# Graph network kernel: three buffer sets in the first phase, index copies two blocks later, six row blocks in the hops

**Profiler page.** The page is one execution under the profiler, slowest core; times in us unless marked ns, Lnnn a source line. Parts: engine busy times, 40 slices in busy tenths (PEclk is TensorE's granted clock), DMA queues, the critical chain, the costliest instruction groups (busy, mean ns, idle before and its releaser), DMA issues.

```text
span 1240.9 us, 21224 instructions
## 1 busy us (share of the span) xinstructions
PE 984.8 (79%) x6411; PEld 686.0 (55%) x6411; DVE 651.4 (52%) x2672; ACT 266.6 (21%) x577; POOL 753.6 (61%) x779
## 2 busy tenths in 40 slices
PE   0786787787787787787879989978898958888976
PEld 0675676676666676665654445545444544444554
DVE  6766776686667675367682212453111354121467
ACT  8232333332232331022230000242000233000001
POOL 5466666566666665666625666664666665666663
PEclk9999999999999999978779999888899989998987
DMA  5222222222222222355535444564444565444565
GB/s 149 61 80 85 82 84 88 78 82 85 85 80 85 80 80 81 97 156 164 169 115 170 133 134 130 154 195 131 128 134 133 155 190 187 135 131 137 159 195 154
DMA packets 69209, 153.61 MB, mean 124 GB/s; under 512 B 15174, under 2 KB 38960, under 8 KB 69138
## 3 DMA queue, kind: packets, MB, share of 16 engines
q0 software_dynamic: 41856, 122.21, 34.4%
q1 hardware_dynamic: 27282, 30.49, 7.5%
HBM read 131.41 MB, written 21.23 MB: 123 GB/s over the span
## 4 chain that ended last, share of the span: by engine, by line
PE 46%; DVE 18%; issue 10%; DVEq 7%; another core or an unknown queue 6%; ACT 1%; DMA 1%; POOL 0%; ACTq 0%
PE psA L1400 16%; PE psA L1302 7%; PE psW L1400 6%; DVEq L870 4%; PE psG L1283 3%; PE psG L1376 3%; PE psH L1376 3%; PE psW L1283 2%; DVE hp L947 2%; DVE A L890 2%; PE psA L1274 2%; DVE hp L1114 2%; DVE hp L944 1%; DVE hp L936 1%
## 5 line engine op out<-in xcount | busy, mean ns | idle before, releaser
L552 POOL DMA_INDIRECT rows<-hp_d,src x360 | 347.8, 966 | 205.9 <-issue 86.3
L504 POOL DMA_INDIRECT rows<-x_in,stage x224 | 220.6, 985 | 145.4 <-ACT stage L595 81.9
L1400 PE MATMUL psA<-A,hp 128*128 128x512 bf16 x900 | 222.2, 392 | 10.4 <-issue 10.4
L1283 PEld LDWEIGHTS psG<-hp,rows 128*128 128x128 f32 x592 | 138.0, 331 | 58.4 <-DVE acc L881 37.8
L1302 PE MATMUL psA<-W,acc 128*128 128x256 f32 x388 | 136.7, 490 | 40.8 <-issue 13.3
L1283 PE MATMUL psG<-hp,rows 128*128 128x32 f32 (+1 forms) x592 | 135.7, 395 | 27.8 <-DVE acc L881 20.5
L591 ACT CAST hp<-psA 128x800 bf16<-128x800 f32 x140 | 115.6, 827 | 180.0 <-DVE A L890 80.6
L1400 PEld LDWEIGHTS psA<-A,hp 128*128 128x128 bf16 x900 | 84.2, 100 | 110.0 <-issue 32.4
L1175 DVE TENSOR_TENSOR acc<-acc,psG 128x128 f32 x90 | 26.0, 288 | 194.1 <-remote 111.5
L1274 PE MATMUL psA<-hp 128*128 128x400 bf16 x280 | 116.8, 521 | 10.5 <-ACT hp L591 10.3
L1302 PEld LDWEIGHTS psA<-W,acc 128*128 128x128 f32 x388 | 86.6, 242 | 59.1 <-issue 30.4
(11 more groups left out here) (192 smaller groups left out, 1432.9 us busy)
## 6 DMA issues: line engine op xcount, KB each, us to landing
hp_d<-hp SPq DMA_DIRECT2D x75, 192.0 KB
rows<-hp_d,src POOLq DMA_INDIRECT x360
rows<-x_in,stage POOLq DMA_INDIRECT x224
x_d<-ring SPq DMA_DIRECT2D x25, 128.0 KB
ring<-x_d SPq DMA_DIRECT2D x25, 128.0 KB
ring<-x_in SPq DMA_DIRECT2D x24, 128.0 KB
out<-ring SPq DMA_DIRECT2D x24, 128.0 KB
W<-x_in,stage POOLq DMA_INDIRECT x72
```

What stands on the lines that cost most here:

```text
L504: pool.indirect_dma_start(row_slot(p, k), None, x, bass.IndirectOffsetOnAxis(ap=stage[:, at:at + 1], axis=0)).then_inc(S[0]["landed"][p][b ...
L552: pool.indirect_dma_start(rows[:, k, :], None, hp_d[(f - 1) % 2], bass.IndirectOffsetOnAxis(ap=column, axis=0)).then_inc(r["landed"][k // ...
L1283: last = mm(share(0, b)[:, h, 0:width], row_slot(p, k)[:, h * P:(h + 1) * P], hot_w[p][:, k, 0:width], start=k == slots[0], stop=k == slot ...
L1400: last = mm(psD(g, h), hp[:, t, part, h * P:(h + 1) * P], A[:, t, g * GC:(g + 1) * GC], start=t == 0 and part == 0, stop=t == NT - 1 and p ...
```

**Old kernel.**

| what | value |
|---|---|
| median of 3 runs | 1241.02 us (1239.78 to 1241.8) |
| profiled execution, its own time | 1242.69 us |
| span of the profiled execution | 1240.9 us |
| PE (matmul) busy | 984.8 us, 79% |
| DVE (VectorE) busy | 651.4 us, 52% |
| POOL (GpSimd) busy | 753.6 us, 61% |
| ACT (ScalarE) busy | 266.6 us, 21% |
| mean granted TensorE clock | 0.939 |

**Task.**

```python
def L0(h, sym_norm, W, b, src, dst):
    msg = (h @ W)[src] * sym_norm[:, None]
    agg = segment_sum(msg, dst, 3125)
    return relu(agg + b)

def L1(x, W, b, src, dst):                 # W: 3 x 256 x 256
    h = x
    for i in range(3):
        h = h * out_norm[:, None]          # max(out degree, 1) ** -0.5
        h = segment_sum(h[src], dst, N)
        h = h * in_norm[:, None]           # max(in degree, 1) ** -0.5
        h = h @ W[i] + b[i]
        if i < 2: h = relu(h)
    return h

x = layernorm(x + L0(x, edge_weight, W0, b0, src, dst))
x = layernorm(x + L1(x, W1, b1, src, dst))
```

**Change tried.** The looped units of the first phase get a third buffer set (rows in `ring`, one more set of one-hots and unit tables), and run in groups of three: unit 0, then 12 groups. The build covers whole groups, so with targets below 1536 reaching into unit 34 it takes units 35 and 36 too, and their targets are summed 32 columns wide and no longer 64. ScalarE's copies of indices for the unit `SETS` later are issued two blocks behind its evacuations. The 12 late units keep two sets. In the hops six row blocks are used in turn, and a gather waits for the block six earlier. The last, all-padding chunk is left out; tile 22 of the linear layer moves into the unrolled part of the first phase, and into the last unit of hops 2 and 3; `acc` is cleared for hop 1 by ScalarE, tile by tile; `W0` shares memory with the last part of `W1`, which is loaded after the linear layer of the first phase.

```diff
-SETS = 2
-NPAIRS = NU // 2
-assert NU == 2 * NPAIRS + 1
+SETS = 3
+LATE_SETS = 2
+NGROUPS = NU // SETS
+assert NU == SETS * NGROUPS + 1
...
+ROW_BLOCKS = 6
...
-TAILS = {8: (0, 2), 9: (2, 5), 10: (5, 8), 11: (8, 12), 12: (12, 16), 13: (16, 20), 14: (20, 22)}
+REST = 23
+TAILS = {8: (0, 2), 9: (2, 5), 10: (5, 8), 11: (8, 12), 12: (12, 16), 13: (16, 20), 14: (20, REST)}
...
 LOOP_UNITS = NU - LATE_UNITS
-LOOP_PAIRS = LOOP_UNITS // 2
-assert LOOP_UNITS == 2 * LOOP_PAIRS + 1
+LOOP_GROUPS = LOOP_UNITS // SETS
+assert LOOP_UNITS == SETS * LOOP_GROUPS + 1
 LATE_TAILS = {i: (2 * i - 2, 2 * i) for i in range(1, LATE_UNITS)}
-LATE_REST = 2 * LATE_UNITS - 2
+LATE_REST = 2 * LATE_UNITS - 1
+CHUNKS = -(-E // P)
...
-REST = 22
+REST_1 = 22
...
+BEHIND = 2
...
-    return max([settled(u - FIRST), *late])
+    return max([settled(u - FIRST), *late, LATE_REST if u == NU - 1 else 0])
...
+def slots_of(b, u=0):
+
+    return [k for k in range(b * BC, (b + 1) * BC) if u * UC + k < CHUNKS]
...
-        W0 = sb("W0", [P, HALVES, D], F32)
...
-        rows = sb("rows", [P, UC, PARTS * D], BF16)
+        rows = sb("rows", [P, ROW_BLOCKS * BC, PARTS * D], BF16)
...
+        W0_at = (HOPS - 1) * HALVES * D
+        W0 = W1_f[:, W0_at:].rearrange("p (h d) -> p h d", h=HALVES)
...
+        hot_w2 = in_hp([P, UC, W], F32).rearrange("p (k m) -> p k m", k=UC)
+        assert at[0] <= (LATE_REST - 1) * PARTS * D
+        at[0] = (LATE_REST - 1) * PARTS * D
+        hot_w = [in_hp([P, UC, W], F32).rearrange("p (k m) -> p k m", k=UC) for _ in range(LATE_SETS)]
+        hot_w.append(hot_w2)
...
+            if p == LATE_SETS:
+                return ring[:, k * D:k * D + D]
             n = p * UC + k
-            return rows_f[:, n * D:n * D + D] if n < UC + UC // 2 else W1_f[:, (n - UC - UC // 2) * D:][:, 0:D]
+            return rows_f[:, n * D:n * D + D]
+
+        def row_of(n, k):
+
+            return n % ROW_BLOCKS * BC + k % BC
...
+                    unit(u, p, use, j * NU + u, j * nbu + u if build else None, j * (SETS * NGROUPS) + u)
...
+                with eng.Fori(0, nbg) as m:
+                    group(m, j, True)
...
+                ngl = loop_groups_of(eng)
+                with eng.If(nbg < ngl):
+                    with eng.Fori(nbg, ngl) as m:
+                        group(m, j, False)
+                if after_loops:
+                    after_loops(j, ngl)
...
-            return q * UB + UB + b + 1 if first else q * UB + b + 1
+            return q * UB + (SETS - 1) * UB + b + 1 if first else q * UB + b + 1
...
-                    sp.wait_ge(LATE["done"], LATE_UNITS * UB)
+                    sp.wait_ge(s["lin"], NT)
...
-                    gather_unit(1, j * NU + 2 * m + 1, j)
-                    gather_unit(0, j * NU + 2 * m + 2, j)
+                with pool.Fori(1, loop_groups_of(pool)) as m:
+                    for p in (*range(1, SETS), 0):
+                        gather_unit(p, j * NU + SETS * m + (p or SETS), j)
...
+                for b, k in [(b, k) for b in range(UB) for k in slots_of(b, u)]:
                     if k % BC == 0:
-                        if i < SETS:
-                            pool.wait_ge(S[0]["done"], end + (i * UB + UB + b + 1))
+                        if i < LATE_SETS:
+                            pool.wait_ge(S[0]["done"], end + (i * 2 * UB + UB + b + 1))
                             pool.sem_inc(s_tick, 1)
                         else:
-                            pool.wait_ge(LATE["done"], (i - SETS) * UB + b + 1)
+                            pool.wait_ge(LATE["done"], (i - LATE_SETS) * UB + b + 1)
                     pool.indirect_dma_start(row_slot(p, k), None, x,
                                             bass.IndirectOffsetOnAxis(ap=src[:, u * UC + k:u * UC + k + 1], axis=0)
                                             ).then_inc(LATE["landed"][p][b], 16)
@@ -543,15 +579,16 @@
             extra = extra_rounds_of(pool)
...
+                if f > 1:
+                    pool.wait_ge(prev["lin"], HEAD)
+                    pool.memset(acc[:, :, 0:HEAD * P], 0.0).then_inc(s["clear"], 1)
+                    pool.wait_ge(prev["lin"], NT)
+                    pool.memset(acc[:, :, HEAD * P:], 0.0).then_inc(s["clear"], 1)
+
+                def hop_gather(r, n, k, column):
+                    pool.indirect_dma_start(rows[:, row_of(n, k), :], None, hp_d[(f - 1) % 2],
                                             bass.IndirectOffsetOnAxis(ap=column, axis=0)
-                                            ).then_inc(r["landed"][k // BC], 16)
+                                            ).then_inc(r["landed"][n % ROW_BLOCKS], 16)
...
+                    for k in [k for b in range(UB) for k in slots_of(b, FIRST + i)]:
+                        n = i * UB + k // BC
                         if k % BC == 0:
-                            pool.wait_ge(s["done"], i * UB + k // BC + 1)
+                            pool.wait_ge(s["done"], n + 1 if n < UB else n + 1 + UB - ROW_BLOCKS)
                         at = (FIRST + i) * UC + k
-                        hop_gather(s, k, src[:, at:at + 1])
+                        hop_gather(s, n, k, src[:, at:at + 1])
...
-                    act.wait_ge(S[0]["done"], (q + SETS) * UB + b + 1)
-                    stage_block(u + SETS, p, b)
+                    if b >= BEHIND:
+                        stage_next(u, p, q, b - BEHIND)
+                    elif not isinstance(u, int):
+                        stage_next(u - 1, (p - 1) % SETS, q - 1, b + UB - BEHIND)
+
+            def stage_next(u, p, q, b):
+
+                act.wait_ge(S[0]["done"], q * UB + (SETS * UB + b + 1))
+                stage_block(u + SETS, p, b)
+
+            def stage_rest(j, loop_groups):
+                last = loop_groups * SETS
+                for b in range(UB - BEHIND, UB):
+                    stage_next(last, 0, j * NU + last, b)
...
+                        if f == 0:
+                            nc.scalar.copy(acc[:, :, m * P:(m + 1) * P],
+                                           zcol[:, 0:1].unsqueeze(2).to_broadcast([P, HALVES, P])
+                                           ).then_inc(S[1]["clear"], 1)
...
-            v("ts", scf[:, 1:2], scf[:, 1:2], 3.0, None, ALU.max)
+            v("ts", scf[:, 1:2], scf[:, 1:2], float(SETS + 1), None, ALU.max)
```

In the program of TensorE:

```diff
+                def gather_block(r, q, e, n, landed, u=0):
+
+                    b = n % UB
+                    slots = slots_of(b, u)
+                    pe.wait_ge(r["landed"][n % ROW_BLOCKS], landed)
                     if b % 2 == 0:
                         pe.wait_ge(r["hot"], e * 2 + b // 2 + 1)
                         pe.wait_ge(r["added"], q * UB + b + 2)
...
                 for i in range(HOP_UNITS):
                     for b in range(UB):
-                        gather_block(s, i, i, b, (i * 16 + 16) * BC)
+                        u = FIRST + i
+                        n = i * UB + b
+                        gather_block(s, i, i, n, landed_by(f, n), u)
                         to = min(LEAD + (i * UB + b + 1) * (GD * NT - LEAD) // (DENSE_UNITS * UB), GD * NT)
                         for n in range(at, to):
                             dense_tile(n)
                         at = to
-                        lo, hi = TAILS.get(i, (0, 0))
+                        lo, hi = tails_in(f, i)
                         if i in TAILS and b == 0:
                             pe.wait_ge(s["aggr"], (min((hi - 1) * P // GC, GD - 1) + 1) * HALVES)
                             pe.wait_ge(s["added"], i * UB + UB)
@@ -1449,7 +1508,7 @@
                 if f == 1:
                     pe.wait_ge(s["degs"], HOP_UNITS * UB + UB)
                     turn(len(SCALED) - 1)
-                for t in range(REST, NT):
+                for t in range(REST_1 if f == 1 else REST, NT):
```

More of the change, by code:

```diff
@@ L66 @@
 LOOP_UNITS = NU - LATE_UNITS
-LOOP_PAIRS = LOOP_UNITS // 2
-assert LOOP_UNITS == 2 * LOOP_PAIRS + 1
+LOOP_GROUPS = LOOP_UNITS // SETS
+assert LOOP_UNITS == SETS * LOOP_GROUPS + 1
 LATE_TAILS = {i: (2 * i - 2, 2 * i) for i in range(1, LATE_UNITS)}
-LATE_REST = 2 * LATE_UNITS - 2
+LATE_REST = 2 * LATE_UNITS - 1
+CHUNKS = -(-E // P)
+assert CHUNKS > CH - BC
 COUNTED = 3
-REST = 22
+REST_1 = 22
 DEGREES = {6: (0, 8), 10: (8, 16), 12: (16, 20), 13: (20, 22)}
-SCALED = [*DEGREES.values(), (REST, NT)]
-PADU = 2
+SCALED = [*DEGREES.values(), (REST_1, NT)]
+PADU = SETS
 HEAD = 21
@@ L88, in needed, with tails_in @@
     late = [hi for i, (lo, hi) in LATE_TAILS.items() if LOOP_UNITS + i <= u + 1]
-    return max([settled(u - FIRST), *late])
+    return max([settled(u - FIRST), *late, LATE_REST if u == NU - 1 else 0])
+def tails_in(f, i):
+    lo, hi = TAILS.get(i, (0, 0))
+    return lo, min(hi, REST_1) if f == 1 else hi
+def slots_of(b, u=0):
+    return [k for k in range(b * BC, (b + 1) * BC) if u * UC + k < CHUNKS]
 SPREAD = 16
@@ L114, in gnn_program @@
         src = sb("src", [P, CH + PADU * UC], I32)
-        dst_i = sb("dst_i", [P, CH], I32)
```

(95 more changed lines are left out.)

22 lines of the change are left out of this document (4 added, 18 removed).

**Estimate beforehand.** The looped first phase was taken as paced mostly by VectorE (306 of 440 us busy), the hops' last four units as latency-bound. The sum was 1241 + 8 - 10 - 3 = 1236 us, between 1222 and 1250.

**After the run.** Slower: a run takes 2.1% more time than it did.

The change made the kernel slower: 1266.58 us median (1259.97 to 1274.88), beside 1241.83 us for the kernel before in the same measurement; ratio 1.021, 95% interval 1.0175 to 1.0246, so 22 to 31 us. The forecast was 1236 us, faster.

What follows compares the result with a forecast made beforehand.

Steps and rivals of the forecast that it cites:

- two added builds: Looped first phase, units 35 and 36: 11 us on VectorE, part hidden behind the loops, counted as +8 us.
- 10 gained in the hops: Last four units of each hop: six row blocks let GpSimd run ahead, about -3.5 us a hop, -10 us in all.
- 3 gained by small parts: The tile moved forward and the clearing taken from GpSimd were to give -3 us.
- later index copies: Looped first phase: next to nothing expected, since the gathers do not pace it and GpSimd is already a unit ahead.
- The third set: Looped first phase: next to nothing expected; VectorE's one-hot buffer reuse waits for the previous unit's build, later than the release brought forward.
- the strongest case against: Hops: if the stall is no lack of rows, only the added builds remain, none hidden: 1249 us; chance of slower 0.31.
- the stall in the hops: Last four units of a hop: 5.4 us in which VectorE waits for something unseen, probably for rows.

**Why the prediction was wrong.**

The forecast was 1236 us, from 8 us lost to two added builds, 10 gained in the hops and 3 gained by small parts; the kernel took 1266.6. The loss of 2.1% has three causes of about one per cent each, shown by undoing each alone and with the others: the groups of three buffer sets (14 us), the later index copies (13 us) and the six row blocks in the hops (11 us). The rest of the change gives back one per cent. The step that failed by most is that more row blocks shorten the hops. These are the ratios to the kernel before; all else of the change is in each of them:

| buffer sets | copies | row blocks | ratio |
|---|---|---|---|
| 3 | two blocks later | 6 | 1.0210 (the change) |
| 3 | two blocks later | 4 | 1.0130 |
| 3 | at once | 6 | 1.0109 |
| 3 | at once | 4 | 1.0025 |
| 2 | two blocks later | 6 | 1.0109 |
| 2 | at once | 6 | 1.0006 |
| 2 | at once | 4 | 0.9899 |

Each step of one part can be read three times. Three sets in groups of three: 0.0101, 0.0103, 0.0126, mean 0.011 or 13.6 us. Later copies: 0.0101, 0.0105, 0.0103, so 12.8 us. Six row blocks: 0.0080, 0.0084, 0.0107, mean 0.009 or 11.2 us. The rest: -0.0101, so -12.5 us. By the intervals of the ratios a single reading is uncertain by some 4 to 8 us. That the sum comes to the 25 us measured is no proof, since all terms are taken from one table; that the three readings of each part agree is. Most of them compare two chips, with 1241 and 1257 us for the kernel before. For the later copies the reading taken one way round (0.0101) agrees with the two taken the other way (0.0105 and 0.0103), so it is not the chip.

- *The six row blocks were to give 10 us; they cost 11.* This term failed by most, with its sign. The step was that the last four units of a hop wait for rows, so that more rows ahead shorten the hop. The gathers did end sooner: with everything else equal the stretch of hop 2 from the end of the dense matmuls to the last gather fell from 35.9 to 30.1 us. But gathers had moved into the dense stretch before it (98 instead of 94), which grew from 138.4 to 143.8 us at slightly less TensorE busy time (124.9 and 122.2 us), and what follows the last gather grew from 15.4 to 17.9 us: 2.1 us lost in this hop. In the changed kernel the dense stretch is longer than in the kernel before in all three hops, by 5.7 to 5.9 us. That is the stretch that was overlooked: TensorE is busy for nine tenths of it and has no time to give. What makes it idle there is not shown: its gaps have no releaser in the profile, and lie mostly inside the runs of short gather matmuls.
- *The later index copies were to do nothing; they cost 13 us.* The step was to ask only whether gathers have slack. They have: in the looped units of the kernel before, a block's gathers are issued at least 13 us, in the median 17.5 us, ahead of the first matmul that reads them. The copies sit in the queue of ScalarE, though, which also evacuates the builds. The loops did get longer: with three sets they took 460.9 and 469.3 us with the later copies, 451.6 and 456.2 with the copies at once, and with two sets 458.8 against 445.1 and 442.7. How a later copy does this stays open. TensorE's wait for the evacuations was longer with the later copies (6.3 and 12.1 us against 4.7 and 0.9 with three sets, 35.5 against 9.1 and 24.4 with two), which is too little and too uneven to be all of it. Something else went along: between 60 and 480 us, 48 and 51 of VectorE's register and semaphore instructions, most of which take under 0.1 us, took 0.6 to 0.8 us with three sets and the later copies, and 25 and 25 with the copies at once; with two sets 69 against 51 and 58. No run shows which of the two leads to the other.
- *The third set was to give next to nothing.* Its use was judged rightly, as far as the traces go: the median lead of the gathers rose from 17.5 to 26.8 us, and in no trace is a wait in the loops put down to their landing. What it gives or costs alone was not measured, since every run with three sets also has groups of three or six. The prediction charged the groups of three with two added builds alone, and that step failed: they cost 14 us.
- *The two added builds were to cost 8 us.* Added alone to the kernel before they cost 1.4 us (-1 to +4). The step that failed is adding VectorE's durations as if it paced every unit.
- *Not foreseen: the length of the loop body.* VectorE runs 183 instructions in a pass of two units and 273 in one of three. With three units each pass but the first began with 3.2 to 3.5 us of idle time, and with five packets of 8 KB on an instruction queue: 37.7 us of gaps, 11 of them large, where the kernel before has 4.6. A body of four units and 363 instructions, with only two sets, showed the same and cost 9.3 us, so the body's length is a cause by itself. The Trainium skill has a rule that fits: "Runtime: NRT & Kernel Launch", section "Instruction fetch mechanics", says that a taken branch to a target outside the window of loaded code forces a fetch before the engine goes on. It puts the window at 512 instructions for most engines, held as two blocks of 256 and filled ahead in sequence. The trace agrees with the rule; a body of 273 instructions, well under the whole window but more than one block, was already loaded anew.
- *Not foreseen either: unit 0.* It takes 15.6 to 16.5 us in every trace with three sets and 9.3 to 9.5 in every trace with two, whatever the body's length, so 6 to 7 us are lost before the first pass. Four to seven of VectorE's register and semaphore instructions took 0.6 to 0.8 us each in it with three sets, none with two, during or just after GpSimd's gathers of the third set.
- *How much of the 14 us is the loading of code* stays open, then. Six units to a pass took 23 us of gaps away and left the ratio at 1.0222; gaps at the head of a pass were made up, or lost again, in the units behind it, which take from 11.1 to over 15 us without any such gap in the kernel before.
- *The moved tile, the clearing by ScalarE and the rest were to give 3 us.* They give 12.5 (0.9899, 0.9872 to 0.9926); which of them does was not tried.

So the range ended at 1250 us for want of the later copies and of all that the groups of three cost beyond the builds, and the strongest case against, that the stall in the hops is no lack of rows, still took six blocks for harmless. That the miss was no larger is luck: the rest of the change gave 9.5 us more than forecast.

**What to carry to other kernels.**

Before a loop over buffers is unrolled further, count the instructions of the longest engine's body (here 183 stayed loaded and 273 did not), and look after the change for idle time at the first instruction of a pass and for packets on the instruction queues: deeper buffering that needs a longer body pays for it. Look at the start, too, where the gathers of a further set are issued beside the first unit's work. Buffers added for a wait in one stage let transfers start in the stage before; price them there. And where a change has several parts, a table with each of them undone is worth more than the trace of the whole: here a gain of one per cent lay hidden under three losses of one.

**What the runs showed of the hardware.**

From a backward jump over 183 instructions of VectorE to its next instruction there were at most 0.3 us, in all five traces with such a body. Over 273, 363 or 543 instructions there were 2.2 to 3.7 us, at every one of the 57 jumps of six traces, each with a burst of packets of 8192 bytes on q14 (56 more of them for the 11 jumps of the changed kernel). At the units inside a body of 543 instructions no such gap appeared: code without a jump was there in time.

VectorE's short register instructions sometimes take 0.6 to 0.8 us instead of under 0.1, and this goes with GpSimd's gathers. Over unit 0 and the loops of all eleven traces, it befell 546 of the 13542 that began within 2.5 us after the start of a gather on GpSimd, and 5 of the 2684 that began later. What the two share is not shown.
